# Windowed attention with 64-row products, and a layer norm that is centred by a matrix: one core

**Trace summary.** One profiled execution on the slowest core, in us unless ns is written; L12 is line 12 of the kernel. 1 busy time (PEld: TensorE's weight loads), 2 busy tenths in 40 slices (PEclk: granted clock), 3 DMA queues, 4 the chain that ended last, 5 costly groups with the idle time before them and its releaser, 6 DMA issues. The chain is left out here.

```text
span 1986.3 us, 58980 instructions
## 1 busy us (share of the span) xinstructions
PE 1820.3 (92%) x21168; PEld 1383.2 (70%) x21168; DVE 1725.2 (87%) x3888; ACT 1478.1 (74%) x2647; POOL 1293.8 (65%) x724
## 2 busy tenths in 40 slices
PE   3947999999999999999999999999999999999984
PEld 2524777777677777677777677777677777677774
DVE  5779889889889889889889889888889888989975
ACT  3335787788787788788788788788788788788772
POOL 2538667667667667667667667667667667667651
PEclk7868999999999999999999999999999999999996
DMA  3001321222321222321222321222321222221220
GB/s 126 1 0 43 97 61 46 63 63 55 103 61 46 62 63 57 102 63 44 62 63 58 100 63 45 61 63 60 99 63 45 60 63 61 66 63 47 59 64 22
DMA packets 80673, 121.49 MB, mean 61 GB/s; under 512 B 16776, under 2 KB 29574, under 8 KB 79750
## 3 DMA queue, kind: packets, MB, share of 16 engines
q1 hardware_dynamic: 80646, 121.14, 22.9%
HBM read 19.36 MB, written 1.05 MB: 10 GB/s over the span
## 5 line engine op out<-in xcount | busy, mean ns | idle before, releaser
L1157 POOL TENSOR_TENSOR rot<-rot,root 128x1024 f32<-128x1024 f32 x192 | 365.4, 1903 | 492.6 <-DVE root L1025 492.6
L710 PE MATMUL r<-wqkv,xs 128*128 (+1 forms) x1152 | 527.8, 594 | 4.6 <-ACT xs L861 3.7
L1142 POOL TENSOR_TENSOR rot<-rot,rot_sin 128x1024 f32<-128x1024 f32 x192 | 451.5, 2375 | 0.0
L890 ACT ACTIVATE squares<-r 128x512 f32<-128x512 f32 x384 | 229.1, 597 | 258.6 <-PE r L710 255.1
L710 PEld LDWEIGHTS r<-wqkv,xs 128*128 128x128 f32 x1152 | 204.7, 191 | 193.3 <-issue 186.5
L987 DVE TENSOR_TENSOR rot_sin<-r,table 128x512 f32<-128x512 f32 x384 | 245.4, 680 | 0.0
L982 DVE TENSOR_TENSOR rot<-r,table 128x1024 f32<-128x1024 f32 x192 | 234.1, 1220 | 9.7 <-ACT squares L890 6.2
L1149 POOL TENSOR_TENSOR squares<-squares 128x512 f32<-128x512 f32 x192 | 241.5, 1281 | 0.0
L715 PE MATMUL r<-square,rot 128*128 128x128 f32 x1536 | 205.5, 278 | 39.1 <-DVE rot_sin L987 30.2
L1162 POOL TENSOR_TENSOR sm<-sm,rowmax 128x1024 f32<-128x1024 f32 x96 | 182.7, 1903 | 64.6 <-DVE rowmax L1035 64.6
L874 ACT ACTIVATE kT<-r 64x1024 f32<-64x1024 f32 x192 | 195.7, 1019 | 35.2 <-PE r L715 34.1
(11 more groups left out here) (130 smaller groups left out, 3271.7 us busy)
## 6 DMA issues: line engine op xcount, KB each, us to landing
vwin<-vtok SPq DMA_DIRECT2D x576, 128.0 KB, 2.3
vwin<-vtok SPq DMA_DIRECT2D x384, 64.0 KB, 2.0
wqkv<-in_wqkv SPq DMA_DIRECT2D x6, 1536.0 KB, 6.4
wo<-in_wo SPq DMA_DIRECT2D x6, 512.0 KB, 3.9
w<-in_w SPq DMA_DIRECT2D x6, 341.0 KB, 3.1
x<-in_x SPq DMA_DIRECT2D x4, 256.0 KB, 3.7
rope<-in_rope SPq DMA_DIRECT2D x1, 1024.0 KB
out_x<-y SPq DMA_DIRECT2D x4, 256.0 KB, 2.3
```

The source lines that it names most:

```text
L710: pe.matmul(dst[:, c * 512:(c + 1) * 512], xs1[:, u, 0:P], w.rearrange("p a n -> p (a n)"), start=True, stop=True).then_inc(S[done], 1)
L890: last = act.activation(squares[:, k, c * 512:(c + 1) * 512], src[:, c * 512:(c + 1) * 512], ACT.Square)
L1142: pool.tensor_tensor(r, r, rot_sin[:, k, :, :, :].rearrange("p h a d -> p h (a d)"), ALU.add)\
L1157: pool.tensor_tensor(r, r, bcast(root[:, k * HEADS:(k + 1) * HEADS], 2, DH), ALU.mult)\
```

**Starting point.**

- median of 3 runs: 1988.04 us (1986.83 to 1988.2)
- the profiled execution: 1988.08 us, span 1986.3 us
- TensorE matmul busy: 1820.3 us (92%)
- VectorE busy: 1725.2 us (87%)
- ScalarE busy: 1478.1 us (74%)
- GpSimd busy: 1293.8 us (65%)
- granted TensorE clock, mean: 0.972 of full speed

**Task.**

```python
def attn_layer(x, Wqkv, qs, ksc, Wo):          # 16 heads of 64, windows of 32 tokens
    q, k, v = jnp.split(x @ Wqkv, 3, -1)       # then l2norm, scales, rotary on q and k
    ...
    sim = jnp.einsum('bhwie,bhwje->bhwij', bq, bk2) * QK_SCALE   # window and the one before it
    attn = jax.nn.softmax(jnp.where(mask, -big, sim), -1)
    out = jnp.einsum('bhwij,bhwje->bhwie', attn, bv2)
    return out @ Wo

def ffn_layer(x, g, bln, W1, b1, W2, b2):
    mu = x.mean(-1, keepdims=True)
    var = ((x - mu) ** 2).mean(-1, keepdims=True)
    xn = (x - mu) / jnp.sqrt(var + 1e-05) * g + bln
    a, gate = jnp.split(xn @ W1 + b1, 2, -1)
    return a * jax.nn.gelu(gate, approximate=False) @ W2 + b2

for i in range(6):
    x = attn_layer(shift_tokens(x), ...) + x
    x = ffn_layer(shift_tokens(x), ...) + x
```

**Modification.** It has two parts.

*64-row products.* `kT` and `vwin` lose their zero halves. A product of the scores or of the attention now takes one head and 64 rows of the array (the upper or the lower half), and 64 moving columns: 64 products each. The two halves write to different banks of PSUM. The heads change places in the score tile, so `vtok`, the row sums and the order in which the output projection reads `attnT` follow. `copy_k` and `carry_k` are one activation each. Before each of the two stages TensorE increments a semaphore for which nothing waits.

*Norm.* A matrix `center_w`, identity minus 1/128, takes the place of the mean's: TensorE now gives x minus its mean. ScalarE copies that to `xc` (two buffers) and squares it from PSUM, both between the copies of v and that of `pT`. VectorE's `center` goes. Scale and bias become one activation on ScalarE (`ff_affine`), behind `copy_k`. The variance product has one moving column.

```diff
-        kT = sb("kT", [P, 2, FT, 2, WIN + P])
-        vtok = sb("vtok", [P, 2, 2, FT, DH])
-        vwin = sb("vwin", [P, NW, 2, FT, DH])
+        kT = sb("kT", [P, 2, FT, WIN + P])
+        vtok = sb("vtok", [P, 2, 2, FT // 2, 2 * DH])
+        vwin = sb("vwin", [P, NW, FT, DH])
...
+                pe.sem_inc(S["score_begun"], 1)
                 for f in range(FT):
-                    for w in range(NW):
-                        rows = slice(WIN * w, WIN * (w + 1))
-                        last = pe.matmul(dst[rows, f * P:(f + 1) * P], qT[:, f, rows],
-                                         kT[:, u, f, :, WIN * w:WIN * (w + 2)], start=True, stop=True)
+                    for s in range(2):
+                        half = slice(DH * s, DH * (s + 1))
+                        at = 512 * s + 2 * WIN * f
+                        for w in range(NW):
+                            rows = slice(WIN * w, WIN * (w + 1))
+                            last = pe.matmul(dst[rows, at:at + 2 * WIN], qT[half, f, rows],
+                                             kT[half, u, f, WIN * w:WIN * (w + 2)], start=True, stop=True)
...
+                for i in range(FT // 2):
+                    for s in range(2):
+                        for e in range(2):
+                            half = slice(2 * WIN * e, 2 * WIN * (e + 1))
+                            at = 512 * e + DH * (2 * i + s)
+                            for w in range(NW):
+                                rows = slice(WIN * w, WIN * (w + 1))
+                                last = pe.matmul(dst[rows, at:at + DH], pT[half, (FT // 2) * s + i, rows],
+                                                 vwin[half, w, 2 * i + s, :], start=True, stop=True)
...
-                pe.matmul(pm[:, 512:512 + P], mean_w, xs2[:, 0:P], start=True, stop=True).then_inc(S["mean_done"], 1)
+                pe.matmul(pm[:, 512:512 + P], center_w[:, :], xs2[:, 0:P], start=True, stop=True)\
+                  .then_inc(S["center_done"], 1)
...
-                pe.matmul(pm[:, 0:P], xcsq[:, :], mean_w, start=True, stop=True)\
+                pe.matmul(pm[:, 0:1], xcsq[:, :], mean_w[:, 0:1], start=True, stop=True)\
...
-                for s in range(2):
-                    rows = slice(64 * s, 64 * s + 64)
-                    last = act.activation(kT[rows, u, :, s, WIN:WIN + P], src[rows, :, :], ACT.Copy)
-                last.then_inc(S["kT_copied"], 1)
+                act.activation(kT[:, u, :, WIN:WIN + P], src[:, :].rearrange("p (f t) -> p f t", f=FT), ACT.Copy)\
+                   .then_inc(S["kT_copied"], 1)
...
-            def ff_square(n):
-                act.wait_ge(S["centered"], n + 1)
-                act.activation(xcsq[:, :], xc[:, :], ACT.Square).then_inc(S["xc_squared"], 1)
+            def ff_square(n, u):
+                act.wait_ge(S["center_done"], n + 1)
+                act.activation(xc[:, u, :], pm[:, 512:512 + P], ACT.Copy).then_inc(S["centered"], 1)
+                if not (isinstance(n, int) and n == 0):
+                    act.wait_ge(S["var_done"], n)
+                act.activation(xcsq[:, :], pm[:, 512:512 + P], ACT.Square).then_inc(S["xc_squared"], 1)
+
+            def ff_affine(n):
+                act.wait_ge(S["hatted"], n + 1)
+                layer = n // NB
+                act.activation(xn2[:, :], xhat[:, :], ACT.Identity, scale=cols[:, 0, bass.ds(layer, 1)],
+                               bias=cols[:, 1, bass.ds(layer, 1)]).then_inc(S["xn2_ready"], 1)
...
                 dve.wait_ge(S["rstd_spread"], n + 1)
-                dve.tensor_tensor(xhat[:, :], xc[:, :], pm[:, 0:P], ALU.mult).then_inc(S["hatted"], 1)
-                dve.wait_ge(S["hatted"], n + 1)
-                layer = n // NB
-                dve.tensor_scalar(xn2[:, :], xhat[:, :], cols[:, 0, bass.ds(layer, 1)],
-                                  cols[:, 1, bass.ds(layer, 1)], ALU.mult, ALU.add)\
-                   .then_inc(S["xn2_ready"], 1)
+                dve.wait_ge(S["centered"], n + 1)
+                if runs(n - 1):
+                    dve.wait_ge(S["xn2_ready"], n)
+                dve.tensor_tensor(xhat[:, :], xc[:, u, :], pm[:, 0:P], ALU.mult).then_inc(S["hatted"], 1)
```

More of the change, by code:

```diff
@@ L604, in layers @@
         carry2 = sb("carry2", [P, BPB + 1])
-        xc = sb("xc", [P, P])
+        center_w = sb("center_w", [P, P])
+        xc = sb("xc", [P, 2, P])
         xcsq = sb("xcsq", [P, P])
@@ L658, in _, with heads_of @@
         def _(sp):
+            def heads_of(part):
+                return part.rearrange("p i (s d) -> p (i s) d", s=2)
             def spread_v(n, u):
@@ L733, in attend @@
                 pe.wait_ge(S["v_spread"], SPREADS * (n + 1))
[L734 to L738, removed]
+                pe.sem_inc(S["attend_begun"], 1)
+                for i in range(FT // 2):
+                    for s in range(2):
+                        for e in range(2):
+                            half = slice(2 * WIN * e, 2 * WIN * (e + 1))
[4 more added lines that the diff above has]
+                                                 vwin[half, w, 2 * i + s, :], start=True, stop=True)
                 last.then_inc(S["vwin_free"], 1)
@@ L744, in out_project, with ff_center @@
                 for f in range(FT):
-                    last = pe.matmul(pm[:, 512:512 + P], wo[:, f, :], attnT[:, f, :], start=(f == 0),
+                    last = pe.matmul(pm[:, 512:512 + P], wo[:, f, :], attnT[:, (f % 2) * (FT // 2) + f // 2, :],
+                                     start=(f == 0),
                                      stop=(f == FT - 1))
                 last.then_inc(S["wo_done"], 1)
-            def ff_mean(n):
+            def ff_center(n):
                 pe.wait_ge(S["residual1"], n + 1)
-                pe.matmul(pm[:, 512:512 + P], mean_w, xs2[:, 0:P], start=True, stop=True).then_inc(S["mean_done"], 1)
+                pe.matmul(pm[:, 512:512 + P], center_w[:, :], xs2[:, 0:P], start=True, stop=True)\
+                  .then_inc(S["center_done"], 1)
             def ff_var(n):
@@ L870, in copy_k @@
                 act.wait_ge(S["kT_done"], n + 1)
-                src = src[:, :].rearrange("p (f t) -> p f t", f=FT)
-                for s in range(2):
-                    rows = slice(64 * s, 64 * s + 64)
-                    last = act.activation(kT[rows, u, :, s, WIN:WIN + P], src[rows, :, :], ACT.Copy)
-                last.then_inc(S["kT_copied"], 1)
+                act.activation(kT[:, u, :, WIN:WIN + P], src[:, :].rearrange("p (f t) -> p f t", f=FT), ACT.Copy)\
+                   .then_inc(S["kT_copied"], 1)
             def carry_k(n, u):
                 act.wait_ge(S["kT_copied"], n + 1)
[L880 to L883, removed]
+                act.activation(kT[:, 1 - u, :, 0:WIN], kT[:, u, :, P:P + WIN], ACT.Copy).then_inc(S["k_carried"], 1)
             def square(n, k, src, proj, summed, done):
@@ L900, in copy_v @@
                     act.wait_ge(S["v_proj"], 2 * n + c + 1)
-                    last = act.activation(vtok[:, u, :, 4 * c:4 * c + 4, :].rearrange("p s f d -> p f s d"),
+                    last = act.activation(vtok[:, u, :, 2 * c:2 * c + 2, :].rearrange("p e i x -> p i e x"),
                                           src[:, c * 512:(c + 1) * 512]
-                                          .rearrange("p (f s d) -> p f s d", f=FT // 2, s=2), ACT.Copy)
+                                          .rearrange("p (i e x) -> p i e x", i=2, e=2), ACT.Copy)
                 last.then_inc(S["v_copied"], 1)
@@ L947, in step @@
                     copy_k(n + 1, 1 - u, a)
-                if runs(n - 1):
-                    ff_square(n - 1)
+                if runs(n - 2):
+                    ff_affine(n - 2)
                 if runs(n + 3):
@@ L1113, in step @@
                 if runs(n - 2):
-                    ff_norm(n - 2)
-                if runs(n - 1):
-                    center(n - 1)
+                    ff_norm(n - 2, u)
                 if runs(n + 2):
@@ L1134, in _ @@
             pool.memset(vtok[:, :, :, :, :], 0.0).then_inc(S["cleared_pool"], 1)
-            pool.memset(kT[:, :, :, :, :], 0.0).then_inc(S["cleared_pool"], 1)
-            pool.memset(vwin[:, :, :, :, :], 0.0).then_inc(S["vwin_free"], 1)
+            pool.memset(kT[:, :, :, :], 0.0).then_inc(S["cleared_pool"], 1)
+            pool.memset(vwin[:, :, :, :], 0.0).then_inc(S["vwin_free"], 1)
             def add(n, u, k, turned, added):
```

35 lines of the change are left out of this document (19 added, 16 removed).

**After the run.** Faster: a run takes 5.1% less time than it did.

The changed kernel takes 1887.27 us (median of 4 runs, 1881.67 to 1891.36) against 1987.76 us of the kernel before: ratio 0.9493, 95% interval 0.9466 to 0.952. The profiled execution took 1885.08 us.

The account below looks back on a forecast made before the run. Bound: a chain of waits through VectorE, TensorE and ScalarE, 18.41 us a round. 95 rounds x 1.12 = 106, plus 2 at the start, off 1988.08 gives 1880; 2 given back at layer ends: 1882 us, range 1863 to 1945.

Parts of the forecast that it names:

- the circle: Closed chain of waits through VectorE, TensorE and ScalarE that sets a round: 18.41 us, forecast to become 17.29.
- The kT copy: On ScalarE, one activation of 128 rows replaces two of 64: 2.07 becomes 0.92 to 1.02 us, gaining 1.05 to 1.15.
- The scale-and-bias activation: On ScalarE behind the kT copy, in xcsq's place: 0.22 us, at most 0.31, without waiting for xhat.
- Small tiles: TensorE's score and attention stages fall from 1.97 to 1.1 us each; TensorE from 18.04 to about 16.2 a round.
- Rival 2: Slower: instruction hand-out bounds TensorE's score and attention stages, 3.94 us each; +330, 2320 us; chance 0.04.
- They bring nothing by themselves: Removing VectorE's centring (274 ns) and scale-and-bias operation (905 ns) gains nothing alone, since VectorE waits 1.17 us for the GELU.
- The waits: VectorE still waits about 1.1 us each time for the GELU; TensorE's transposes of k wait longer than now for rot_sin.
- Layer ends: Five rounds also wait for the w2 transfer, which comes earlier only by the attention stage's saving; 2 us given back.
- Start: GpSimd's clears of kT and vwin are halved, 3.9 us less, of which the last squares allow about 2.
- Rival 3: Slower: the loop's code no longer stays resident and is fetched again; about +300, near 2300 us; chance 0.08.
- Rival 1: On TensorE the row halves take turns, leaving it about 17.9 us a round; gain 45, 1942 us; chance 0.10.
- Rival 4: Another chain, through ScalarE from exp on, takes over at once; gain some 0.7 us a round, 1920 us; chance 0.10.

Follow-up runs that it names:

- Run 3: The changed kernel with kT copied in two activations of 64 rows again, instead of one: 1997.49 us, ratio 1.0045.
- run 2: The kernel before with the new norm only, keeping 128-row products and two kT copies: 2000.61 us, ratio 1.0061.
- run 1: The changed kernel with the norm of before, so the kernel before plus 64-row products and one kT copy: 1960.72 us, ratio 0.986.
- run 5: The changed kernel with 32 instead of 64 moving columns per score product and every second attend product left out: 1876.33 us.
- run 6: The changed kernel with scale and bias back on VectorE, right behind xhat: 1909.62 us, ratio 0.9602.
- run 4: The changed kernel with staging of the next input moved behind the copy of attnT on ScalarE: 1874.0 us, ratio 0.942.
- run 7: run 4 plus the norm's spread, xhat and the scale-and-bias activation each one place earlier: 1851.24 us, ratio 0.9304.
- run 8: run 7 plus the multiplication of the rotary tables by the scales one place earlier on VectorE: 2000.21 us, ratio 1.0058.

**Why the prediction came out as it did.**

Forecast 1882, measured 1887.27. The mechanism of the round held: one kT copy less on the circle, 1.10 us a round where 1.12 was forecast. That the sum comes so near is in part luck. In the round a dearer activation (+0.17) is nearly offset by a shorter stretch ahead of the GELU (-0.12), not foreseen; outside the rounds the layer ends gained 7 us more than forecast, and the first seven rounds lost as much.

- **The kT copy.** 2.07 to 0.92 of the circle: the term of 1.05 to 1.15, at its upper end. Run 3 is the proof.
- **The scale-and-bias activation.** I took 0.22 with 0.31 as the bound; it takes 0.40 to the next start (0.49 by itself). The bound had been taken from a square without a scale and a bias of its own for each row, and was too narrow; whether the scale, the bias or the function costs it, no run separates. It didn't wait for `xhat`.
- **Table load to GELU.** Shorter by 0.12, not foreseen. It goes with the kT copy: 1.52 in the three kernels with two copies (before, runs 2 and 3), 1.40 or 1.41 with one (after, runs 1 and 5). Why isn't settled. GELU to gate is the same over a pair.
- **Small tiles.** 1.1 us forecast, 1.50 and 1.61 measured. The first waves do run as the rows of before suggested, faster even: 22 matmuls had begun after 0.18 us, 8 before. But the whole stage has another pace:

```profile
953.88:954.06 0.18, 0.18 (x22) 0.18 (x30) 1.00 1.00 228
953.88:955.46 1.58, 1.58 (x128) 1.42 (x128) 1.00 0.77 198
```

  8 ns a matmul in the burst, 12 over the stage. The step that failed was to carry the first instants over to 128 matmuls; run 5 shows that the number of products sets it. Rival 2 named this kind of bound, with a stage of 3.94 us; a stage got cheaper all the same (1.97 to 1.61 and 1.50), and TensorE went from 18.04 to 16.7 to 16.9 instead of 16.2, and stayed off the circle. The prediction also says that the smaller tiles are needed to make room on TensorE; with 18.04 us busy before this is plausible, but no run has the single kT copy with products of 128 rows. The rule of the Trainium skill weighed there, "TensorE: Matmul & The Clock Gate", section "Wait — 56ns, not 53.3ns?", would have given 3.2 us a stage; the measured 1.58 decides against it for matmuls in different tiles.
- **"They bring nothing by themselves" (VectorE's two operations).** Wrong, and the forecast didn't show it only because both operations went together with the kT copy. Run 1: with the centring in place, queued behind scale and bias, ScalarE's square waits 0.93 us and the kT term doesn't arrive. Run 6: scale and bias alone are worth 22 us. I had looked at VectorE's wait for the GELU, 1.17 us, and not at who waits for the two results: `xcsq` for the centring, and the up products, on which the GELU itself waits, for scale and bias.
- **The waits.** VectorE's for the GELU was to stay near 1.1 us; it is 0.51, with another 0.50 in front of `attn`, and `table` ahead of the gate takes 0.87 instead of 0.41 us. So VectorE is busy for 16.10 and 16.02 us of a round, not for the 15.3 of the prediction. TensorE's for `rot_sin` was to get longer; it did so barely, 42.2 us over 129 times against 36.9 over 127, 0.35 against 0.34 in the rounds shown.
- **Layer ends.** I gave back 2 us there; they gained 5 x 2.2. The `w2` wait of TensorE's matmuls did grow, from 6.0 to 8.5 us over the five, but before, the scale-and-bias operation on VectorE lasted 2.3 us at each, since it began just behind GpSimd's second addition and ended with it, and it is gone. The kernel before; run 6, which has it back and takes 19.76 us for that round; and run 1, where it begins ahead of the second addition and the round takes 18.34:

```profile
528.22 4.69 POOL L1142 TENSOR_TENSOR rot<-rot,rot_sin 128x1024 f32<-128x1024 f32 x2
...
530.66 2.34 DVE L1074 TENSOR_SCALAR xn<-xhat,cols 128x128 f32<-128x128 f32 x1 [0.26 <-DVE xhat L1071]
```

```profile
519.13 2.12 DVE L1087 TENSOR_SCALAR xn<-xhat,cols 128x128 f32<-128x128 f32 x1 [0.26 <-DVE xhat L1084]
```

```profile
527.83 4.69 POOL L1153 TENSOR_TENSOR rot<-rot,rot_sin 128x1024 f32<-128x1024 f32 x2
...
529.78 0.51 DVE L1085 TENSOR_SCALAR xn<-xhat,cols 128x128 f32<-128x128 f32 x1 [0.26 <-DVE xhat L1082]
```

- **Start.** The halved clears brought 2.99 where I took 2. But the first seven rounds lose 1.67 where five of them should have gained 5.5. TensorE stalls three times inside stages of small tiles, twice in steps that are written out and once in the first pass of the loop, 5.1 us together against these 7.2:

```profile
197.82 0.66 PE L752 MATMUL r<-vwin,pT 64*32 64x64 f32 x41 [1.30 <-issue]
...
221.68 0.32 PE L737 MATMUL r<-kT,qT 64*32 64x64 f32 x9 [1.97 <-issue]
...
270.90 0.35 PE L752 MATMUL r<-vwin,pT 64*32 64x64 f32 x16 [1.79 <-issue]
```

  They wait for nothing that the profile shows. Behind the first and the third, stalls of 1.30 and 1.79 us, the granted clock falls to 0.5, its lower level (mean 0.61 from 201 to 204 us, 0.67 from 273 to 276), and the up products behind the third take 2.58 us instead of 1.59; behind the second, of 1.97 us, it stays at 1.00. Stalls stand at the same instructions, 41, 9 or 10, and 16 or 17 matmuls ahead of the end of their stages, in runs 1, 3, 4, 6 and 7 too (0.58 to 2.24 us); the kernels with 128-row products have none there, and run 5, with fewer instructions, has one, in another place. So they go with the place in the code, and a late load of code is likely. But the code queue moved a packet only in the first one (195.4 to 197.9), none in the second (219.7 to 221.7) and in the third (268.9 to 271) only one packet on the other instruction queue, q14; the cause isn't shown.
- **Rival 3** (the loop's code falls out): 24 packets in all against 16, none from 300 to 1800 us, in the loop behind its first passes. Refuted. **Rival 1:** refuted by run 5. **Rival 4** (the path through ScalarE from `exp` on): didn't come true, the kT copy still waits 0.38 us for TensorE against 0.39. The next circle that run 4 found, 0.14 us behind, is another one, through the up products.

**What to carry to other kernels.**

Where one edit uncovers a wait that the other takes away, the two are to be priced together, along the circle: alone they gave -28 and +12 us, together -100. Before work on a waiting engine is called free, ask who waits for its result, and for the instructions behind it and ahead of the engine's own wait. And look out for VectorE operations of the kinds that were held here beside GpSimd's additions (a product of two SBUF tiles, the scale-and-bias operation from SBUF to SBUF) ahead of something urgent: they last until the addition ends. Reductions and the reciprocal, with both ends in SBUF too, were not held.

**What the runs showed of the hardware.**

- VectorE's `table` product (both operands and result in SBUF) has taken 0.41, 0.87, 1.09 and 1.69 us in the rounds shown. In the changed kernel it ended 0.29 us after GpSimd's additions (953.90 against 948.92 + 4.69 = 953.61), in run 7 0.28 (666.58 against 666.30), in run 8 0.28; in run 6 it began at 681.58, with the additions over at 681.56, and took 0.41. `xhat`, with an operand in PSUM, takes 0.23 in the middle of the same addition (950.05). The reciprocal (SBUF to SBUF, 0.25 us at 949.88) and the reduction `ss` (0.68 us at 950.20) run through it as well. So the product isn't slowed down, but held until the other is over. The Trainium skill says it so in "SBUF — State Buffer", section "Who interferes with whom": a VectorE instruction with two SBUF inputs and a GpSimd instruction that reads SBUF exclude each other for a whole instruction, and the later one blocks. The traces agree, for VectorE as the later one. The scale-and-bias operation on VectorE is held too, though only one of its operands is a tile in SBUF, beside the two columns of scale and bias: it took 0.51, 0.84, 2.12 and 2.34 us. At the layer end it was over at 533.00, GpSimd's additions at 528.22 + 4.69 = 532.91; and its 905 ns beside the centring's 274 stood in the rows of before, which the prediction left unexplained.
- Matmuls of 64x32 tiles with their weight loads take 1.50 to 1.61 us for a stage of 64 products, 20 ns for each product more, and nearly the same with 32 moving columns instead of 64 (1.54 against 1.61 us); in the first 0.2 us they go faster, 8 ns a matmul against 12.
- ScalarE's activation with scale and bias read for each row takes 0.49 us for 128x128, 0.40 to the next start; the square without them (`xcsq` before) 0.31 and 0.22.
